# Three elementwise operations of a linear attention leave GpSimd, and two reorderings

### Which function is being tuned?

```python
x = x + linear_attention(layernorm(x))   # 8 heads of 128, chunks, solved triangle, state carried on
x = x + ffn_fp4(layernorm(x))            # gate, up, down; inputs and weights quantized in blocks of 16
x = x + softmax_attention(layernorm(x))  # 16 heads of 64, rotary
x = x + ffn_fp4(layernorm(x))

# linear attention, per head and chunk (k normed, v and k_beta scaled by beta):
A = inv(I + tril(k_beta @ k.T * L, -1))
v_new = A @ v - (A @ (k_beta * decay_exp)) @ S
o     = (k * de) @ S + tril(k @ k.T * L) @ v_new
S     = chunk_total_decay * S + (k * dw).T @ v_new
```

### What was edited?

`b_rhs` on GpSimd, which added `VB` and `TM` in SBUF, is dropped: the solve multiplies by both and adds in PSUM. The squares `usq` go from GpSimd to ScalarE, and ScalarE's `square` moves from beat 2 to beat 5. The decayed keys `ud` go from GpSimd to VectorE. The second half of the output projection moves from beat 12 to beat 11, and its residual from beat 1 of the next chunk to beat 12. In the softmax attention the rotation moves one step earlier.

```diff
 # pool_attn_a
-    def b_rhs(t):
-        po.wait_ge(S["c_tm"], t + 1)
-        po.wait_ge(S["p_vb"], t + 1)
-        if t:
-            po.wait_ge(S["c_w"], t)
-        po.tensor_tensor(out=m.aB[:], in0=m.aVB[t % 4][:], in1=m.aTM[:], op=ALU.add).then_inc(S["c_b"], 1)
-    def usq(t):
...
-        po.tensor_tensor(out=m.aUSQ[:], in0=m.aXT[t % 4][:], in1=m.aXT[t % 4][:], op=ALU.mult).then_inc(S["p_usq"], 1)
-    def ud(t):
...
-        po.tensor_tensor(out=m.aUD[t % 4][:], in0=m.aXN[t % 2][:], in1=m.DW[:], op=ALU.mult).then_inc(S["p_ud"], 1)
...
-        if b == 1 and 0 <= C:
-            b_rhs(C)
-        if b == 2 and 0 <= P < NT:
-            usq(P)
-        if b == 3 and 0 <= P < NT:
-            ud(P)
 # pe_attn_a
     def solve(t):
-        pe.wait_ge(S["c_b"], t + 1)
+        pe.wait_ge(S["c_tm"], t + 1)
+        pe.wait_ge(S["p_vb"], t + 1)
         pe.wait_ge(S["n_ev"], NB * (t + 1))
         for h in range(H):
-            i = pe.matmul(m.headf(2, h), hs(m.aY[t % 2], h), hs(m.aB, h), start=True, stop=True)
+            pe.matmul(m.headf(2, h), hs(m.aY[t % 2], h), hs(m.aVB[t % 4], h), start=True, stop=False)
+            i = pe.matmul(m.headf(2, h), hs(m.aY[t % 2], h), hs(m.aTM, h), start=False, stop=True)
...
-        if b == 12 and 0 <= C:
+        if b == 11 and 0 <= C:
             oproj(C, 1)
 # pe_attn_b
-                if 10 <= i < 12:
-                    soft.rotate_two(w, i - 10)
+                if 9 <= i < 11:
+                    soft.rotate_two(w, i - 9)
 # act_attn_a
+    def usq(t):
+        ac.wait_ge(S["p_xnT"], t + 1)
+        if t:
+            ac.wait_ge(S["p_nrm"], t)
+        ac.activation(out=m.aUSQ[:], in_=m.aXT[t % 4][:], func=AF.Square).then_inc(S["p_usq"], 1)
...
-        if b == 2 and 0 <= C - 1:
+        if b == 2 and 0 <= P < NT:
+            usq(P)
+        if b == 5 and 0 <= C - 1:
             square(C - 1)
 # dve_attn_a, tm
         if t:
-            v.wait_ge(S["c_b"], t)
+            v.wait_ge(S["c_w"], t)
...
+    def ud(t):
+        v.wait_ge(S["p_xn"], t + 1)
+        if t >= 4:
+            v.wait_ge(S["c_s"], t - 3)
+        v.tensor_tensor(out=m.aUD[t % 4][:], in0=m.aXN[t % 2][:], in1=m.DW[:], op=ALU.mult).then_inc(S["p_ud"], 1)
...
+        if b == 12 and 0 <= C:
+            residual(C, 1)
         if 0 <= P < NT:
+            if b == 3:
+                ud(P)
...
-        if b == 1 and 0 <= C - 1:
-            residual(C - 1, 1)
...
-    residual(15, 1)
```

More of the change, by code:

```diff
@@ L79 @@
     "n_pe", "n_ev",
-    "c_t", "c_tm", "c_b", "c_w", "c_wev", "c_s", "c_sev", "c_qw", "c_o", "c_oT", "c_oTev", "c_p", "c_res", "c_sq",
+    "c_t", "c_tm", "c_w", "c_wev", "c_s", "c_sev", "c_qw", "c_o", "c_oT", "c_oTev", "c_p", "c_res", "c_sq",
     "q_in0", "q_in1", "q_in2", "q_in3", "q_rnd", "q_done", "q_tr", "q_ev", "q_out0", "q_out1", "q_out2",
@@ L177, in __init__ @@
         self.aUSQ, self.aLM, self.aZ = at("a_usq", D, BF16), at("a_lm", D, BF16), at("a_z", D, BF16)
-        self.aTM, self.aB, self.aQW = at("a_tm", D, BF16), at("a_b", D, BF16), at("a_qw", D, BF16)
+        self.aTM, self.aQW = at("a_tm", D, BF16), at("a_qw", D, BF16)
         self.aSC = at("a_sc", D, BF16)
@@ L614, in pool_attn_a @@
     wr = m.w["Wr"].rearrange("(c p) d -> c p d", p=128)
-    def b_rhs(t):
-        po.wait_ge(S["c_tm"], t + 1)
-        po.wait_ge(S["p_vb"], t + 1)
-        if t:
-            po.wait_ge(S["c_w"], t)
-        po.tensor_tensor(out=m.aB[:], in0=m.aVB[t % 4][:], in1=m.aTM[:], op=ALU.add).then_inc(S["c_b"], 1)
-    def usq(t):
-        po.wait_ge(S["p_xnT"], t + 1)
-        if t:
-            po.wait_ge(S["p_nrm"], t)
-        po.tensor_tensor(out=m.aUSQ[:], in0=m.aXT[t % 4][:], in1=m.aXT[t % 4][:], op=ALU.mult).then_inc(S["p_usq"], 1)
-    def ud(t):
[L633 to L637, removed]
-        po.tensor_tensor(out=m.aUD[t % 4][:], in0=m.aXN[t % 2][:], in1=m.DW[:], op=ALU.mult).then_inc(S["p_ud"], 1)
     def nm(t):
```

### Where does the old version spend its time?

The page is one execution under the profiler, slowest core; times in us unless marked ns, Lnnn a source line. Parts: engine busy times, 40 slices in busy tenths (PEclk is TensorE's granted clock), DMA queues, the critical chain, the costliest instruction groups (busy, mean ns, idle before and its releaser), DMA issues.

```text
span 2463.1 us, 43327 instructions; the slowest of 8 cores (2454.6 to 2463.1 us)
## 1 busy us (share of the span) xinstructions
PE 2058.5 (84%) x15296; PEld 1122.7 (46%) x15296; DVE 1745.7 (71%) x2287; ACT 1191.8 (48%) x1413; POOL 221.2 (9%) x125
## 2 busy tenths in 40 slices
PE   1567777777656999999878999999997779999998
PEld 1444544555423555555444444444433335555554
DVE  5898899898724888888734666666656657777775
ACT  2466666666512222222227888888984022222221
POOL 1232332333100000000100000000000000000000
PEclk8689888988877999999989999999999989999999
DMA  7433333332282111111551010000054611111111
GB/s 168 124 100 105 111 104 103 111 107 95 69 266 88 61 61 61 61 61 52 120 137 18 10 18 10 10 10 2 2 184 144 217 38 52 52 52 52 52 43 52
DMA packets 86993, 195.84 MB, mean 80 GB/s; under 512 B 23544, under 2 KB 29048, under 8 KB 86784
## 3 DMA queue, kind: packets, MB, share of 16 engines
q1 hardware_dynamic: 62576, 180.45, 21.5%
q0 software_dynamic: 24208, 12.61, 4.2%
HBM read 150.57 MB, written 55.05 MB: 83 GB/s over the span
## 4 chain that ended last, share of the span: by engine, by line
PE 63%; DVE 19%; issue 10%; DMA 3%; ACT 3%; SPq 2%; DVEq 1%; POOLq 0%; ACTq 0%
PE PS L931 23%; PE PS L1053 12%; PE PS L947 12%; PE PS L1054 5%; PE PS L1045 4%; DVE a_qd L1588 4%; DVE a_st L1577 2%; DVE a_st L1580 2%; DVE qcol L1567 2%; PE PS L913 2%; PE PS L1166 1%; DVE qcol L1574 1%; DMA f_xi<-xa_scr 1%; DMA f_xi<-xb_scr 1%; PE PS L830 1%
## 5 line engine op out<-in xcount | busy, mean ns | idle before, releaser
L931 PE MATMUL PS<-f_wg,f_xqt 128*128 128x512 bf16 (+1 forms) x1536 | 550.3, 366 | 39.4 <-ACT f_xqt L1418 30.0
L931 PE MATMUL PS<-f_wu,f_xqt 128*128 128x512 bf16 (+1 forms) x1536 | 548.3, 366 | 0.0
L1488 ACT ACTIVATE b_p<-PS 128x1024 bf16<-128x1024 f32 x512 | 506.1, 1026 | 68.6 <-PE PS L1045 56.0
L1436 ACT ACTIVATE f_sil<-PS 128x512 bf16<-128x512 f32 x192 | 107.8, 562 | 488.7 <-PE PS L931 488.7
L947 PE MATMUL PS<-f_wdn,f_hqt 128*128 128x512 bf16 x1408 | 309.1, 379 | 4.9 <-ACT f_hqt L1427 4.9
L1864 DVE TENSOR_TENSOR f_h<-PS,f_sil 128x512 bf16<-128x512 f32 x192 | 124.1, 647 | 253.9 <-ACT f_sil L1436 236.2
L1053 PE MATMUL PS<-b_p,b_v 64*128 64x512 bf16 x1024 | 289.7, 378 | 6.9 <-PE PS L1054 4.9
L1054 PE MATMUL PS<-b_p,b_v 64*128 64x512 bf16 x1024 | 291.8, 380 | 0.0
L931 PEld LDWEIGHTS PS<-f_wg,f_xqt 128*128 128x128 bf16 x1536 | 152.0, 99 | 196.6 <-issue 50.3
L931 PEld LDWEIGHTS PS<-f_wu,f_xqt 128*128 128x128 bf16 x1536 | 151.7, 99 | 154.5 <-issue 8.2
L1427 ACT COPY f_hqt<-PS 128x1024 bf16<-128x1024 bf16 (+1 forms) x96 | 86.7, 943 | 259.4 <-PE PS L913 259.4
(11 more groups left out here) (199 smaller groups left out, 3523.4 us busy)
## 6 DMA issues: line engine op xcount, KB each, us to landing
a_st<-wg SPq DMA_DIRECT2D x22, 512.0 KB, 4.6
a_st<-wu SPq DMA_DIRECT2D x22, 512.0 KB, 3.8
f_wdn<-wdq_scr SPq DMA_DIRECT2D x4, 2816.0 KB, 21.2
f_wg<-wgq_scr SPq DMA_DIRECT2D x10, 1024.0 KB, 16.0
f_wu<-wuq_scr SPq DMA_DIRECT2D x10, 1024.0 KB, 16.7
a_x<-x SPq DMA_DIRECT2D x16, 512.0 KB, 4.4
xa_scr<-a_x SPq DMA_DIRECT2D x16, 512.0 KB, 3.4
a_st<-wd SPq DMA_DIRECT2D x16, 512.0 KB, 4.1
```

Source lines behind the costliest of these rows:

```text
L931: i = pe.matmul(m.bankf(b + w, ncols), m.fXQT[:, kc * 128:(kc + 1) * 128], W[:].rearrange("p (r q) -> p r q", q=D)[:, 4 * nch:4 * nch + nc ...
L1436: ac.activation(out=m.fSIL[:, (nch % 2) * 512:(nch % 2) * 512 + ncols], in_=m.bankf(2 * (nch % 2), ncols), func=AF.Silu).then_inc(S["g_sil ...
L1488: ac.activation(out=m.bP[s % 8][:], in_=m.pairf(2 * (s % 2)), func=AF.Exp, scale=0.125).then_inc(S["b_exp"], 1)
```

### How fast was the old version?

| | |
|---|---|
| median of 3 runs | 2464.45 us (2463.09 to 2466.94) |
| profiled execution | 2464.65 us, span of its slowest core 2463.1 us |
| cores' spans | 2454.6 to 2463.1 us |
| VectorE busy in 200-300, 300-400, 400-500, 500-600 us | 87.65, 91.66, 89.86, 89.75 us |
| TensorE busy in the same | 69.82, 73.19, 72.47, 76.20 us |
| ScalarE busy in the same | 66.66, 66.54, 65.79, 67.91 us |
| GpSimd busy in 300-600 us | 32.18 + 30.14 + 32.61 = 94.9 us |
| of it L629, the squares | 8 of 2.05 us, 16.4 us |
| waits of the transposes L745 for the residual L1689, 300-600 us | 18.9 us in 8 waits |

### What was predicted before the run?

VectorE, stretched by GpSimd, was taken to bound the linear attention; 26 to 34 us of relief, less partial losses such as 8 to 16 us of solver matmuls, was counted as 26 us gained: 2438 us, range 2420 to 2456.

### What happened to the run time?

Faster: a run takes 1.8% less time than it did.

The changed kernel takes 2421.44 us (median of 6 runs), 0.982 of the time before (95% interval 0.9806 to 0.9835), about 45 us less. The profiled execution's span is 2420.9 us on its slowest core, against 2463.1 us. Every ratio is to the kernel before, measured again beside the kernel in question.

What follows compares the result with a forecast made beforehand.

Steps and rivals of the forecast that it cites:

- VectorE is disturbed by GpSimd: Linear attention: GpSimd's additions stretch VectorE's quantization operations, L1577 from 1.23 to 2.54 us, about 37 us in 300 to 600 us.
- The size of the relief: Linear attention: 61% of GpSimd's work and of the stretching goes, about 23 us; VectorE net relieved 26 to 34 us over sixteen chunks.
- The decayed keys: Linear attention, moved to VectorE: 8 times 0.7 to 1.25 us, 6 to 10 us given back in 300 to 600 us.
- What arrives of it: Linear attention: not all of VectorE's 26 to 34 us relief shortens the kernel; 26 us counted as gained.
- the loop of TensorE and ScalarE: Newton steps of the linear attention: as VectorE gets faster, their alternation limits more often; no size given.
- TensorE's second set of eight solver matmuls: Solver, in front of the Newton steps: costs TensorE 0.5 to 1 us a chunk, 8 to 16 us in all.
- The net gain of 26 us: Whole kernel: gain counted after relief, added TensorE and ScalarE work, and earlier residual; gives 2438 us.
- The earlier residual: Linear attention: second residual comes earlier; the next chunk's transposes wait 18.9 us for it in 300 to 600 us.
- The rotation: Softmax attention: the reordering is worth a few microseconds either way.
- The way to the other side: Linear attention: late decayed keys hold the state update, extra matmuls lengthen Newton chain; 1.5 us a chunk more than saved, 2475 us.

### Why was the prediction right, and which step of it missed?

**Main cause.** Of the 45 us two stages hold 41. In the linear attention 22.8 us (687.6 to 664.8 us at its end, median of the cores) come from VectorE being held up less by GpSimd, which worked in SBUF beside it, and from a residual that came early enough to matter once VectorE had room: the moves between engines alone gave 11.6 us of it. In the softmax attention 18.0 us (574.9 to 556.9 us) come from moving the rotation one step earlier, which takes away a wait of about 1 us in each of the 24 units with a value projection. The other 4 us lie mostly behind the softmax attention and are not explained.

**That VectorE is disturbed by GpSimd: right, and shown.** With three GpSimd multiplications of constants a chunk added to the changed kernel, whose result nobody uses or awaits, the linear attention took 44.5 us longer and the kernel 2467.6 us; a quantization task went from 3.46 to 4.42 us, where it had been 4.41 us before the change. The Trainium skill, SBUF — State Buffer, in "Who interferes with whom", says that VectorE and GpSimd share a pair of SBUF ports which the one that starts first keeps for its whole instruction, and that VectorE needs it for two SBUF inputs or in a two-port mode. The timeline agrees: a multiplication with two SBUF inputs that takes 1.22 us alone ended 1.08 us after the GpSimd operation beside it did, while a reciprocal under the same operation kept its 0.55 us. The int32 operation of the quantization, with one SBUF input, went from 0.69 to 2.48 us under GpSimd's; that it runs in a two-port mode no run here shows.

**The size of the relief: too low by a fifth or more.** VectorE's quantization operations were stretched by 37 us in 300 to 600 us, and the prediction took 61% of it off, 23 us, as GpSimd lost 61% of its work. Measured by the task it was (4.41 - 3.46) x 30 = 28.5 us. The decayed keys cost 0.664 us each on VectorE, the low end of the 0.7 to 1.25 us supposed. So VectorE was relieved of 3.5 tasks x 0.95 - 0.66 = 2.7 us a chunk, 43 us in sixteen. This is more than the 26 to 34 us of the prediction.

**What arrives of it: less than the relief, as said.** The linear attention became 22.8 us shorter, about half of 43 us, and the moves between engines alone made it 11.6 us shorter. The limit went to the loop of TensorE and ScalarE, as the prediction had it: between 300 and 600 us the quantization operations made 37.8% of the chain that ended last, and none of them 2% after the change, while VectorE, which had hardly waited for the solve (1.9 us), waited 20.1 us for it. The prediction gave TensorE's second set of eight solver matmuls 0.5 to 1 us a chunk. In the traces such matmuls start 0.055 us apart in the changed kernel around 411 us and 0.11 us apart with the moves alone around 388 us, so eight more take 0.4 to 0.9 us. What part they and the squares on ScalarE have in the time wasn't measured apart. The net gain of 26 us was a judgement and not a sum of these terms. That it lies near the 22.8 us is partly luck: the relief was 9 us or more larger than forecast, and more of it was lost on the way.

**The earlier residual: right in sign, but only together with the moves.** With the residual and its half of the projection put back into the changed kernel the linear attention took 8.3 us longer. With the reorderings alone, in the kernel before, it took 6.5 us longer than without them. With the moves alone it was 11.6 us shorter. The two together gave 22.8 us, not the 5.1 us of their sum: the early residual pays only when VectorE has room for it. A second thing moved with it that the prediction didn't have. In 200 to 650 us TensorE's granted clock was 0.87 to 0.88 on all cores with the moves alone and 0.92 to 0.93 with the early residual too, so a part of what the residual gives may be TensorE's faster clock. The runs don't separate the two.

**The rotation: the step that missed.** The prediction took this reordering as worth a few microseconds either way. With the rotation put back alone the kernel took 2439.4 us and the softmax stage 574.6 instead of 556.9 us. The trace of before had the price in its waits: in 1320 to 1820 us TensorE waited 11.9 us for VectorE's rotated queries `b_qt` and 10.8 us for the rotated keys `b_kt`, 23 times about 1 us. ScalarE's exponentials fill 506 us of this stage's 575, and every hold of TensorE delays the scores that they need. The prediction priced the step without these rows, and this term is most of the distance between the 2438 us forecast and the 2421 us measured. The measured time lies only 1.4 us above the lower end of the forecast range.

**The way to the other side** was that the decayed keys on VectorE would hold up the state update while the extra matmuls lengthen the Newton chain. It didn't come: TensorE shows no wait for the decayed keys in 300 to 600 us of the changed kernel, and put back on GpSimd they made the kernel slower, 2428.4 us. The price named for it doesn't add up either: 1.5 us a chunk more than is saved is 24 us in sixteen chunks, which gives about 2488 us and not 2475 us. Why the decayed keys on GpSimd cost 7 us stays open, as they stretched VectorE's operations by no more (about 5 us in 300 us) than they take on VectorE itself (6.0 us).

### What carries over to other kernels?

An operation on GpSimd isn't free because GpSimd has time: look at the durations of VectorE's operations with two SBUF inputs while it runs, and compare them with those of the same line when it is idle. A small reordering must be priced like any other term, from the waits of the stage that it touches; here the waits of 1 us before each value projection were worth 18 us, and the moves between engines 11.6 us by themselves. And gains don't add: a tighter order can cost time while the engine it leans on is full and pay once that engine has been relieved, so parts should be tried together as well as alone.

### What did the runs show that was not expected?

Three GpSimd operations a chunk that do nothing useful cost 44.5 us in 16 chunks, 2.8 us a chunk or 0.93 us for each of them, two fifths of their own 2.35 us. The bf16 product of the decayed keys went from 0.66 to 1.64 us when they ran beside it.

A reordering that removed a wait of 18.9 us in 300 us made its stage 6.5 us longer, since VectorE's queue then held a wait for the projection and its norms came later (TensorE's wait for the norms that VectorE reads from PSUM rose from 5.3 to 15.2 us). By the chain that ended last, of which the quantization operations still made 37%, the removed wait had mostly been slack beside VectorE; that this is the whole reason wasn't tried.

The early residual went with a higher granted clock of TensorE in 200 to 650 us: 0.92 to 0.93 instead of 0.87 to 0.88 after the moves, 0.91 to 0.93 instead of 0.88 to 0.91 without them.
